# 128 contraction rows in the position products, and another route for the first pair's h rows, in a two-layer attention kernel

## The edit

The tables and `q_parts` get 128 rows, the last 32 of them zeros written by ScalarE at the start. The first pair's h is copied directly for variant 0 alone; its variants 1 to 3 go through DRAM with the other pairs. A store waits for its own part of the position products, no longer for the first pair's w rows. h loads put 16 rows down at once. In layer 0 the fold goes ahead of the first value unit, and the adapters of layer 1 go from pair 1 to pair 2. Six more `keep_clock` products go ahead of the scores in each layer.

```diff
-CLOCK = ((22, 2, 4), (5, 2, 4))
+READY = 6
+CLOCK = ((22, 2, 4, READY), (5, 2, 4, READY))
...
-def h_loads(p):
-
-    return 2 * ((p + 1) // 2)
+def h_loads(p, v):
+
+
+    return p // 2 + (1 if p % 2 or v else 0)
...
-        self.tables = sb("tables", [QROWS, 1 + 2 * TABLE], F32R)
+        self.tables = sb("tables", [128, 1 + 2 * TABLE], F32R)
...
-        self.q_parts = sb("q_parts", [QROWS, PAIRS, N], F32R)
+        self.q_parts = sb("q_parts", [128, PAIRS, N], F32R)
...
-    rows = t.q[0][MAIN + KROWS * part:MAIN + KROWS * (part + 1)].rearrange("p v e n -> p (v e) n").bitcast(F32)
-    for b in range(2):
-        for g in range(COLBLOCKS):
-            eng.dma_start(rows[:, :, bass.ts(2 * g + b, GRID // 2)], t.h_parts[part][b::2, 0, bass.ts(g, GRID // 2)].bitcast(F32)
-                          ).then_inc(S.h_first, 16)
+    for e in range(2):
+        row = t.q[0][MAIN + KROWS * part:MAIN + KROWS * (part + 1), 0, e].rearrange("p (g b n) -> p g b n", g=COLBLOCKS, b=2)
+        for b in range(2):
+            lines = t.h_parts[part][2 * e + b::4 * VARIANTS, 0].rearrange("p (g n) -> p g n", g=COLBLOCKS)
+            eng.dma_start(row[:, :, b].bitcast(F32), lines.bitcast(F32)).then_inc(S.h_first, 16)
...
     def place_h(p, i):
-        for v in range(VARIANTS):
-            for part in range(2):
-                source = scratch["h"][part, :, p - 1].rearrange("(r v e) n -> v r e n", v=VARIANTS, e=2)[v]
-                sp.dma_start(t.q[i][MAIN + KROWS * part:MAIN + KROWS * (part + 1), v].bitcast(F32), source).then_inc(S.h_rows[i][v], 16)
+        for v in range(0 if p else 1, VARIANTS):
+            source = scratch["h"][:, p].rearrange("(k v e) n -> v k e n", v=VARIANTS, e=2)[v]
+            sp.dma_start(t.q[i][MAIN:128, v].bitcast(F32), source).then_inc(S.h_rows[i][v], 16)
...
     place_w(0, 0)
-    sp.wait_ge(S.rows[0], 16 * rows_loads(0))
+    sp.wait_ge(S.h_stored, 64)
+    place_h(0, 0)
     place_w(1, 1)
     sp.wait_ge(S.h_first, 16 * 8)
-    sp.wait_ge(S.h_stored, 64)
     place_h(1, 1)
...
-        if part == 0:
-            pool.wait_ge(S.rel_hi, TABLE_UNITS)
-        else:
-            pool.wait_ge(S.rows[0], 16 * rows_loads(0))
+        pool.wait_ge((S.rel_hi, S.rel_lo)[part], TABLE_UNITS)
...
-            src = t.h_parts[part][b::2, 1:PAIRS].rearrange("p u (g n) -> p (u g) n", g=COLBLOCKS)
+            src = t.h_parts[part][b::2].rearrange("p u (g n) -> p (u g) n", g=COLBLOCKS)
...
+    if "fold" in hooks:
+        hooks["fold"]()
     pe.wait_ge(W.wv_set, 2)
     value_unit(0)
+    if "fold" in hooks:
+        pe.wait_ge(G.bias_set, LAYERS)
     value_unit(1)
...
     pe.wait_ge(W.table_set, 1)
+    pe.wait_ge(G.padded, PAIRS)
...
     value_unit(2)
     value_unit(3)
-    if "fold" in hooks:
-        pe.wait_ge(S.v_taken, V_UNITS)
-        hooks["fold"]()
+    pe.wait_ge(S.rel_lo, REL_UNITS - len(REL_BANKS) + 3)
+    keep_clock(clock[3])
...
     for i in range(QK_SPLITS - 1):
         split(i)
+        if i == 2 and "fold" in hooks:
+            hooks["fold"]()
...
+        act.wait_ge(G.idle_set, 1)
+        for p in range(PAIRS):
+            nc.scalar.activation(t.q_parts[QROWS:128, p, :], t.idle[QROWS:128, 0:1].broadcast_to((128 - QROWS, N)), ACT.Copy
+                                 ).then_inc(G.padded, 1)
```

More of the change, by code:

```diff
@@ L228, in __init__ @@
         self.gaps_set = sem("gaps_set")
+        self.padded = sem("padded")
         self.idle_set = sem("idle_set")
@@ L344, in lora_products @@
     for c in range(NC2):
-        last = nc.tensor.matmul(t.acc[0][0:CH, C * c:C * (c + 1)], t.lora_a[:, j, CH * c:CH * (c + 1)], t.lora_b[0:4, j, :],
+        last = nc.tensor.matmul(t.acc[1][0:CH, C * c:C * (c + 1)], t.lora_a[:, j, CH * c:CH * (c + 1)], t.lora_b[0:4, j, :],
                                 start=True, stop=True)
@@ L356, in add_adapters @@
             dst = t.w[:, c, C * j:C * (j + 1)]
-            nc.vector.scalar_tensor_tensor(dst, t.acc[0][0:CH, C * c:C * (c + 1)], LORA_SCALE, dst, ALU.mult, ALU.add
+            nc.vector.scalar_tensor_tensor(dst, t.acc[1][0:CH, C * c:C * (c + 1)], LORA_SCALE, dst, ALU.mult, ALU.add
                                            ).then_inc(W.lora_added, 1)
@@ L410, in own_tables @@
 def own_tables(t):
-    return t.tables[:, 1:].rearrange("p (n b) -> p n b", b=2)[:, :, 0]
+    return t.tables[0:QROWS, 1:].rearrange("p (n b) -> p n b", b=2)[:, :, 0]
 def table_window(t, is_w, line, b):
@@ L503, in store_layer @@
     for part in range(2):
-        if part == 0:
-            pool.wait_ge(S.rel_hi, TABLE_UNITS)
-        else:
-            pool.wait_ge(S.rows[0], 16 * rows_loads(0))
+        pool.wait_ge((S.rel_hi, S.rel_lo)[part], TABLE_UNITS)
         for b in range(2):
-            dst = scratch["h"][part].rearrange("k u (g b n) -> k (u g) b n", g=COLBLOCKS, b=2)[:, :, b]
-            src = t.h_parts[part][b::2, 1:PAIRS].rearrange("p u (g n) -> p (u g) n", g=COLBLOCKS)
+            dst = scratch["h"][64 * part:64 * (part + 1)].rearrange("k u (g b n) -> k (u g) b n", g=COLBLOCKS, b=2)[:, :, b]
+            src = t.h_parts[part][b::2].rearrange("p u (g n) -> p (u g) n", g=COLBLOCKS)
             pool.dma_start(dst, src.bitcast(F32)).then_inc(S.h_stored, 16)
@@ L629, in pair_ready @@
         else:
-            pe.wait_ge(S.h_rows[p % 2][0], 16 * h_loads(p))
+            pe.wait_ge(S.h_rows[p % 2][0], 16 * h_loads(p, 0))
     def project(dst, oc, n, queries, c, start=True, stop=True):
@@ L643, in tensor_layer @@
             pe.wait_ge(S.spread, (VARIANTS - 1) * (p + 1))
-            for v in range(1, VARIANTS if p else 1):
-                pe.wait_ge(S.h_rows[p % 2][v], 16 * h_loads(p))
+            for v in range(1, VARIANTS):
+                pe.wait_ge(S.h_rows[p % 2][v], 16 * h_loads(p, v))
             for u in range(2 * KTILES):
@@ L688, in ahead @@
                 pe.wait_ge(S.spread, (VARIANTS - 1) * p + s // COLBLOCKS)
-                if p:
-                    pe.wait_ge(S.h_rows[p % 2][s // COLBLOCKS], 16 * h_loads(p))
+                pe.wait_ge(S.h_rows[p % 2][s // COLBLOCKS], 16 * h_loads(p, s // COLBLOCKS))
             if m >= S_RING:
@@ L944, in vector_layer @@
             nc.vector.tensor_copy(t.max_t[:], t.acc[p % 2][0:2 * KTILES, 0:128]).then_inc(S.max_copied, 1)
-        elif p == 1:
+        elif p == 2:
             if "weights" in hooks:
@@ L955, in vector_layer @@
             spread(p + 1)
-        if p == 0 and "fold" in hooks:
-            hooks["fold"]()
         normalise(p)
@@ L1085, in adapters @@
         def adapters(j):
-            pe.wait_ge(S[0].normalised, 2)
+            pe.wait_ge(S[0].normalised, 2 * NHALF)
             lora_products(nc, pe, t, io[1], W[1], j)
@@ L1090, in adapters_taken @@
             pe.wait_ge(W[1].lora_added, NC2 * 3)
-        hooks = {"fold": lambda: fold_products(nc, pe, t, G), (1, 0): lambda: pe.wait_ge(G.bias_set, LAYERS),
-                 (1, 4): lambda: adapters(0), (1, 5): lambda: adapters(1), (1, 6): lambda: adapters(2), (2, 0): adapters_taken}
+        hooks = {"fold": lambda: fold_products(nc, pe, t, G), (2, 4): lambda: adapters(0), (2, 5): lambda: adapters(1), (2, 6): lambda: adapters(2), (3, 0): adapters_taken}
         tensor_layer(nc, pe, t, S[0], W[0], t.proj_w[0], G, False, CLOCK[0], hooks)
@@ L1197, in program @@
                         lora_products(nc, pe, t, io[layer], W[layer], j)
-                tensor_layer(nc, pe, t, S[layer], W[layer], t.proj_w[layer], G, True, (0, 0, 0), {})
+                tensor_layer(nc, pe, t, S[layer], W[layer], t.proj_w[layer], G, True, (0, 0, 0, 0), {})
         if_out_of_range(pe, t, program)
@@ L1235, in dram @@
         return nc.dram_tensor(f"scratch_{name}", shape, F32, kind="Internal").ap()
-    scratch = {"h": dram("h", [2, 2 * SIDE, PAIRS - 1, N])}
+    scratch = {"h": dram("h", [2 * 2 * SIDE, PAIRS, N])}
     with ExitStack() as ctx:
```

## The computation

```python
def _L0_conv_ref(x, qkv_w, qkv_b, proj_w, proj_b, rel_pos_h, rel_pos_w):
    ...                                    # 32 x 32 positions, 12 heads of 16
    attn = jnp.einsum('bqc,bkc->bqk', q * SCALE, k)
    rel_h = jnp.einsum('bhwc,hkc->bhwk', r_q, Rh)
    rel_w = jnp.einsum('bhwc,wkc->bhwk', r_q, Rw)
    attn = (attn.reshape(...) + rel_h[:, :, :, :, None] + rel_w[:, :, :, None, :]).reshape(...)
    attn = jax.nn.softmax(attn, axis=-1)
    out = jnp.einsum('bqk,bkc->bqc', attn, v)
    ...
    return out @ proj_w + proj_b
...
    x = x + _L0_conv_ref(_gn(x), ...)
    x = x + _L1_conv_ref(_gn(x), ...)      # 1024 tokens, with adapters on q, k and v
```

## The kernel as it stood

| what | value |
|---|---|
| time, median of 3 | 332.82 us (331.48 to 332.82) |
| profiled execution, its own time | 330.48 us |
| span of its slowest core | 328.7 us (cores 326.3 to 328.7) |
| PE busy | 305.5 us, 93% |
| ACT busy | 236.0 us, 72% |
| DVE busy | 156.4 us, 48% |
| chain that ended last | PE 82%, DMA 4%, ACT 4%, DVE 4% |
| mean granted TensorE clock, that core | 0.905 |

### One profiled run, no edit

The page is one execution under the profiler, slowest core; times in us unless marked ns, Lnnn a source line. Parts: engine busy times, 40 slices in busy tenths (PEclk is TensorE's granted clock), DMA queues, the critical chain, the costliest instruction groups (busy, mean ns, idle before and its releaser), DMA issues.

```text
span 328.7 us, 4260 instructions; the slowest of 8 cores (326.3 to 328.7 us)
## 1 busy us (share of the span) xinstructions
PE 305.5 (93%) x1607; PEld 162.6 (49%) x1607; DVE 156.4 (48%) x260; ACT 236.0 (72%) x273; POOL 41.3 (13%) x46
## 2 busy tenths in 40 slices
PE   8699999999999999999989895899999999999980
PEld 8579986433434443333267895443433344434220
DVE  3868634432491627360687762443525261723160
ACT  1367535999699999999247652599999999999810
POOL 7644103140210000000006110300000000000000
PEclk9878556999999999999999755699999999999997
DMA  7316876497494959400003677746778887820011
GB/s 177 75 36 108 213 114 142 145 178 131 68 119 86 125 92 129 67 0 0 0 3 65 104 209 101 164 126 99 101 113 103 112 110 104 112 51 0 2 48 56
DMA packets 14267, 31.10 MB, mean 95 GB/s; under 512 B 3320, under 2 KB 5176, under 8 KB 14240
## 3 DMA queue, kind: packets, MB, share of 16 engines
q1 hardware_dynamic: 12416, 24.68, 49.1%
q0 software_dynamic: 1712, 6.01, 5.7%
q10 hardware_dynamic: 112, 0.07, 0.1%
HBM read 7.94 MB, written 6.03 MB: 43 GB/s over the span
## 4 chain that ended last, share of the span: by engine, by line
PE 82%; DMA 4%; ACT 4%; DVE 4%; SPq 1%; issue 1%; POOL 1%; ACTq 0%; DVEq 0%
PE scores L608 33%; PE acc L619 29%; PE scores L596 5%; PE scores L635 4%; PE scores L554 4%; DMA q<-split 3%; PE acc L564 2%; PE acc L596 2%; ACT q_parts L735 2%; DMA x<-in_x 2%; ACT probs_ring L773 1%; PE scores L718 1%; PE acc L1016 1%; DVE q L865 1%; PE acc L345 1%
## 5 line engine op out<-in xcount | busy, mean ns | idle before, releaser
L773 ACT ACTIVATE probs_ring<-scores 128x1024 f32<-128x1024 f32 x192 | 185.9, 1022 | 30.5 <-PE scores L608 30.4
L608 PE MATMUL scores<-q,k 128*128 128x512 f32 x384 | 117.1, 429 | 5.4 <-DMA q<-split 5.0
L608 PEld LDWEIGHTS scores<-q,k 128*128 128x128 f32 x384 | 66.8, 193 | 92.2 <-issue 38.7
L619 PE MATMUL acc<-probs_ring,v 128*32 128x512 f32 x768 | 102.7, 607 | 1.3 <-ACT probs_ring L773 1.3
L893 DVE CAST q<-q 112x2048 fp32r<-112x2048 f32 x36 | 43.9, 1275 | 36.6 <-DMA q<-split 13.6
L898 DVE STREAM_TRANSPOSE turned<-acc 128x512 f32<-128x512 f32 x12 | 8.6, 716 | 87.1 <-PE acc L619 87.1
L619 PEld LDWEIGHTS acc<-probs_ring,v 128*32 128x32 f32 x768 | 15.1, 108 | 37.5 <-issue 32.3
L498 POOL CAST q_parts<-q_parts 32x1024 fp32r<-32x1024 f32 x12 | 12.4, 1034 | 91.8 <-ACT q_parts L735 91.0
L554 PE MATMUL scores<-q,split 96*128 96x512 f32 x72 | 20.7, 448 | 3.2 <-DVE split L372 2.4
L596 PE MATMUL scores<-q_parts,tables 96*128 96x192 f32 x96 | 21.0, 390 | 1.4 <-issue 0.9
L596 PEld LDWEIGHTS scores<-q_parts,tables 96*128 96x128 f32 x96 | 20.2, 308 | 1.7 <-issue 1.0
(11 more groups left out here) (84 smaller groups left out, 167.7 us busy)
## 6 DMA issues: line engine op xcount, KB each, us to landing
q<-split SPq DMA_DIRECT2D x24, 256.0 KB, 5.7
scratch_h<-q POOLq DMA_DIRECT2D x8, 640.0 KB, 7.0
q<-scratch_h SPq DMA_DIRECT2D x80, 64.0 KB
k<-late SPq DMA_DIRECT2D x36, 128.0 KB, 8.0
q<-q_parts SPq DMA_DIRECT2D x12, 256.0 KB, 7.0
q<-q_parts SPq DMA_DIRECT2D x12, 128.0 KB, 7.4
q<-q SPq DMA_DIRECT2D x16, 64.0 KB
x<-in_x SPq DMA_DIRECT2D x4, 192.0 KB, 4.5
```

The source lines that it names most:

```text
L608: last = nc.tensor.matmul(dst[:, half(n)], t.k[p % 2][:, e, bass.ts(KEY_TILES[s], 128)], t.q[p % 2][:, KEY_TILES[s] % VARIANTS, e, half(n) ...
L619: last = nc.tensor.matmul(t.acc[p % 2][VW * m:VW * (m + 1), :], t.v[:, p, KEY_TILES[s], HD * e:HD * e + VW], probs[:, e, half(n)], start=( ...
L773: nc.scalar.activation(t.probs[n % P_RING][:, e, :], score_buffer(t, m)[:], ACT.Exp, bias=-SHIFT).then_inc(S.exp_done, 1)
```

## On the chip

The edit cost 1.8% of the run time.

| | before | after |
|---|---|---|
| median | 332.15 us (330.93 to 332.82, 4 runs) | 337.9 us (337.67 to 338.07, 4 runs) |
| ratio | | 1.0177, 95% interval 1.0143 to 1.021 |
| profiled execution, its own time | 330.48 us | 337.67 us |
| span of its slowest core | 328.7 us | 335.9 us |
| mean granted clock, slowest core | 0.905 | 0.923 |

The change is slower by 5.75 us, although TensorE's clock was higher and its busy time shorter.

What follows compares the result with a forecast made beforehand. In the stage ahead of each layer's scores, TensorE and then a transfer were taken to set the pace. Layer 1's 4.5 us, less 1 for variant 1, plus layer 0's 2 made 5.5: 332.8 to about 327.3 us, range 322.5 to 333.5.

Steps and rivals of the forecast that it cites:

- The 128 rows keep the clock, with a little over even odds, and save 2.9 us a layer: Position products ahead of the scores: more rows hold the clock at 1.00, 16 units saving about 2.9 us a layer.
- The w rows land 1 to 2 us sooner after issue: Transfer ahead of the first scores: with first-pair h copies cut to a quarter, w rows land 1 to 2 us sooner.
- The early fold makes VectorE's splits end 2 to 2.5 us later and delays the products of layer 0: Layer 0, before the position products: VectorE waits for the fold, splits end 2 to 2.5 us later than 28.52.
- About 1 us for variant 1 coming back from DRAM: Layer 1: variant 1's return from DRAM costs about 1 us, taken off that layer's gain of about 4.5 us.
- The adverse case: Clock still falls to 0.50, layer 0 keeps 2.5 us delay, stores hold w rows and pair 0's variants: about 335 us.

## Looking back

### Why the prediction was wrong

The forecast was 327.3 us, 5.5 us faster, in a range of 322.5 to 333.5. The kernel took 337.9 us, 5.75 us slower.

**The main cause.** Two of the moves put work in front of the transfer that starts the scores. Made alone in the kernel before, they cost 4.4 and 5.8 us, and the whole change costs 5.75: the fold ahead of the first value unit gave 336.5 us (ratio 1.0146, 1.0079 to 1.0212), and the low store freed of its wait gave 337.9 us (ratio 1.0186, 1.0116 to 1.0256). The fold holds up VectorE's splits of q and with them the position products of layer 0, by 3.1 us (median of the eight cores; 4.07 on the slowest). The low store travels while SyncE issues the first pair's copies and slows those issues, in both layers. With the fold alone put back in the changed kernel it took 334.2 us, so the fold is 3.7 of the 5.75 us there. The other 2.1 us are what the early store costs less what the remaining moves give. Counted from the first position product, the first scores start 24.0 and 23.7 us in, and 20.4 and 19.9 with the low store put back; in the kernel before it was 22.8 and 22.6 (medians of eight cores, layer 0 and layer 1). So the early store costs 3.7 and 3.8 us at this point and the remaining moves give 2.4 and 2.7; how that gain splits among them was not run.

**"The 128 rows keep the clock, with a little over even odds, and save 2.9 us a layer."** The rows did what was hoped for the clock, but later and for less. The granted clock still fell to 0.50 in the slowest core and returned to 1.00 within the stage, and the second value units took 2.8 us instead of 5.3. With 128 rows alone, the stage from the first position product to the last copy became 13.3 us instead of 14.8 in layer 1, 1.5 us and not 2.9: a unit at the high clock took 0.72 us there and not 0.67, and some of the first units still ran at the low clock. And this hardly reached the time: 128 rows alone gave 331.75 us, ratio 1.0 (0.9977 to 1.0024). The step that failed is that a shorter product stage starts the scores sooner by as much. In layer 1 of the kernel before, SyncE was already the last:

```profile
190.60 7.02 SPq L430 DMA_DIRECT2D q<-q  x8
...
197.44 0.56 DVE L881 TENSOR_TENSOR split<-scores,split 128x384 fp32r<-128x384 f32 x1 [0.30 <-ACT split L753]
...
197.67 0.58 SPq L453 DMA_DIRECT2D q<-split  x1
```

The last copy of products ended at 198.00 us, and the low w rows were issued at 198.30, behind the issue of the high ones, which ended at 198.25. With the products shorter, SyncE's eight copies set the moment outright, and TensorE, idle for 8.22 us, began the scores at the low clock as before.

The Trainium skill, "TensorE: Matmul & The Clock Gate", Part 1, says that the clock gate is set by how busy the engine has been recently, with two levels. The trace shows the two levels, 0.50 and 1.00. But TensorE was counted busy 4.00 of 4.00 us both in the 96-row stage at 0.50 and in the 128-row stage at 1.00, so the busy time of the profile alone doesn't tell them apart; here the measurement decides.

**"The w rows land 1 to 2 us sooner after issue."** Right, even low: from the issue of the low w rows to the first scores it took 7.82 and 8.65 us before, 5.95 and 5.94 after. What the step left out is when they are issued. SyncE issues the h copies first, and with the store in flight it needed 9.4 and 9.1 us for eight of them instead of 7.3 and 7.0. Counted from the first position product, the low w rows left 17.9 and 17.4 us in, not 15.1, though the products had become quicker. This is the costliest miss: the prediction took the store's extra bytes for a matter of landing time alone, and put the time of SyncE's issues at nothing.

The Trainium skill, "DMA: Bandwidth & Descriptors", section "Issuing engines are not separate DMA queues", says that transfers issued from GpSimd and SyncE run on the same DMA engines and interleave. The runs agree and add to it: the issue itself got slower, since eight small copies took SyncE 9.4 us while the store flew and 7.15 us when half of it had been put behind them.

**"The early fold makes VectorE's splits end 2 to 2.5 us later and delays the products of layer 0."** The direction was right and the size too small. On the slowest core the splits that the position products need end 17.77 us after the first q product and not 14.51, 3.26 us later, of which VectorE idles 3.05. The products start 4.07 us later, since on this core the value products behind the fold also ran at the low clock, 5.44 us instead of 2.82; the clock, which the prediction left out, is thus the last 0.8 us. On the median core the delay is 3.1 us. The forecast has layer 0 gain about 2 us in all. The 3.33 us that the fold leaves at the end of the stage bring nothing: with the fold moved alone, the first scores start 22.7 us after the position products and not 22.8 (medians), as the w rows are still travelling.

**"About 1 us for variant 1 coming back from DRAM."** No such wait is seen in the changed kernel. TensorE works without a gap from the first scores to the next group, and this span is 4.98 and 5.40 us against 5.02 and 4.84 before (medians), within the scatter from core to core. That holds only with the early store: with the low store put back it is over 10 us.

**The adverse case** was set at 335 us, on the condition that the clock falls to 0.50, that the fold's delay stays and that the stores hold up the w rows. The last two came, and the time was above 335 us although the clock came back, so they should have had a case of their own, with a price from SyncE's issues.

### What to carry to other kernels

Before shortening a stage, list everything that must end for the next one to start, the issuing engine's queue included; here products and SyncE's issues ended within 0.4 us of each other, and 1.5 us taken off the products changed the whole time by nothing that could be measured. A large background store that is harmless after the critical copies can cost over 3 us a layer in front of them, so look at the issue times of the small copies and not at the bytes alone. Moving work out of a wait for a transfer gains nothing. Work that a second engine must wait for costs that engine's wait too: the fold's 2.05 us on TensorE held VectorE for 3.05. And compare the same span over all cores before half a microsecond on one of them is explained.

### What the runs showed of the hardware that was not expected

- SyncE's issue of a copy slows while GpSimd's store is in flight. In the changed kernel three of the 16 KB copies took 1.40 to 1.46 us each; over the sixteen of both layers, with the low store put back behind them, the median was 0.69 us. The kernel before has the same thing in small: the two copies that it issued at 192.66 and 194.11 us, with the first half of the store in flight, took 1.41 and 1.50 us and the other six of that layer 0.61 to 0.67. The rows are for layer 1 of the kernel before, for layer 1 of the changed kernel, and for both layers with the low store put back (shortest, median and longest in ns):

```profile
L430 SPq DMA_DIRECT2D q<-q x8: 614/649/1502, 190.6 to 197.0; - x8
L434 SPq DMA_DIRECT2D q<-q x8: 616/1301/1469, 197.2 to 205.0; - x8
L434 SPq DMA_DIRECT2D q<-q x16: 604/686/1452, 41.1 to 207.1; - x16
```

  What holds SyncE in these issues was not tried. The store isn't the only thing that can do it: one copy of k rows, at 192.64 us of the changed kernel, took 1.31 us before the store had begun.
- 128 contraction rows brought the granted clock from 0.50 back to 1.00 where 96 rows of the same width did not, with 32 rows of zeros as the only difference. With the rows alone it was 0.64 in the window 186 to 190 us and 1.00 from 190; with 96 rows it was 0.50 in both. From 192 us to the end of that stage it was 0.50 on all eight cores with 96 rows and 1.00 on all eight with 128.
- Behind sixteen products of one column, 2.05 us of a fully busy TensorE, the clock fell at once on some cores and not on others. With the fold moved alone, the value products behind it took 5.44 us on three cores, 4.65 and 3.81 on two, and 2.92 on three; in the kernel before, with no fold ahead of them, they took 2.82 on all eight. Whether the single columns do it, or the later place of the value products, was not tried.
